# Moving the end of a softplus from VectorE to TensorE and ScalarE, and reordering the row, in a Mamba block

**Trace summary.** One profiled execution on the slowest core, in us unless ns is written; L12 is line 12 of the kernel. 1 busy time (PEld: TensorE's weight loads), 2 busy tenths in 40 slices (PEclk: granted clock), 3 DMA queues, 4 the chain that ended last, 5 costly groups with the idle time before them and its releaser, 6 DMA issues.

```text
span 3625.4 us, 63634 instructions
## 1 busy us (share of the span) xinstructions
PE 2995.0 (83%) x19452; PEld 1934.9 (53%) x19452; DVE 3360.8 (93%) x2581; ACT 2935.2 (81%) x6460; POOL 3305.9 (91%) x1669
## 2 busy tenths in 40 slices
PE   6678888888888888888888888888888888888876
PEld 3445555555555555555555555555555555555544
DVE  0599999999999999999999999999999999999996
ACT  4788888888888888888888888888888888878774
POOL 0599999999999999999999999999999999989996
PEclk8789999999999899999989999999999999999988
DMA  7555555555655555655555555555555555555431
GB/s 223 160 172 165 173 170 170 163 175 167 178 160 173 174 161 173 178 160 174 172 167 168 176 162 177 171 163 177 164 173 175 164 166 173 171 155 174 144 114 58
DMA packets 277564, 601.38 MB, mean 166 GB/s; under 512 B 27025, under 2 KB 93841, under 8 KB 277234
## 3 DMA queue, kind: packets, MB, share of 16 engines
q1 hardware_dynamic: 277234, 597.27, 55.0%
HBM read 477.89 MB, written 119.28 MB: 165 GB/s over the span
## 4 chain that ended last, share of the span: by engine, by line
POOL 51%; issue 33%; DVE 8%; PE 3%; ACT 1%; DMA 1%; POOLq 1%; SPq 0%; DVEq 0%; ACTq 0%
POOL h L1051 34%; POOL dbu L1060 9%; POOL dbu_third L1069 4%; POOL dtx L1076 4%; DVE h L942 3%; DVE ps_dbu L932 2%; DVE h L963 2%; DVE h L975 1%; POOLq L245 1%; PE ps_sum L542 1%; DMA xs_rows<-xs 1%; DMA xsh<-xs_rows 0%; PE ps_in L461 0%; PE ps_zo L554 0%; PE ps_in L488 0%
## 5 line engine op out<-in xcount | busy, mean ns | idle before, releaser
L1051 POOL TENSOR_TENSOR h<-h,c_bc 128x1024 f32<-128x1024 f32 x1024 | 2400.3, 2360 | 171.6 <-DVE h L963 100.7
L773 ACT ACTIVATE dec<-rep,a_neg 128x256 f32<-128x256 f32 x2816 | 1192.9, 496 | 226.2 <-DVE h L942 224.9
L942 DVE TENSOR_TENSOR_SCAN h<-dec,ps_dbu 128x1024 f32<-128x1024 f32 x512 | 1169.4, 2284 | 42.9 <-ACT dec L773 1.4
L542 PE MATMUL ps_sum<-h,fold 128*32 128x256 f32 x8192 | 694.2, 412 | 558.2 <-POOL h L1051 557.2
L932 DVE TENSOR_TENSOR ps_dbu<-rep,ps_b 128x1024 f32<-128x1024 f32 (+1 forms) x768 | 875.4, 1140 | 30.7 <-DVE h L975 0.5
L542 PEld LDWEIGHTS ps_sum<-h,fold 128*32 128x32 f32 x8192 | 165.6, 111 | 941.0 <-POOL h L1051 784.7
L525 PE MATMUL ps_zo<-xz,w_in 128*128 128x256 f32 x2048 | 643.6, 469 | 1.3 <-issue 1.3
L1060 POOL TENSOR_TENSOR dbu<-rep,b_bc 128x1024 f32<-128x1024 f32 x256 | 605.3, 2364 | 0.0
L802 ACT ACTIVATE ps_dbu<-rep,a_neg 128x256 f32<-128x256 f32 x1024 | 447.0, 468 | 193.7 <-DVE h L963 162.7
L975 DVE TENSOR_TENSOR_SCAN h<-ps_dbu,dbu 128x512 f32<-128x512 f32 x512 | 593.8, 1201 | 7.5 <-ACT ps_dbu L802 6.7
L525 PEld LDWEIGHTS ps_zo<-xz,w_in 128*128 128x128 f32 x2048 | 456.6, 234 | 186.7 <-issue 115.1
(11 more groups left out here) (92 smaller groups left out, 2631.7 us busy)
## 6 DMA issues: line engine op xcount, KB each, us to landing
rep<-dtx_rows SPq DMA_DIRECT2D x512, 512.0 KB, 4.7
dtx_rows<-dtx SPq DMA_DIRECT2D x512, 128.0 KB
xs_rows<-xs SPq DMA_DIRECT2D x128, 262.0 KB, 2.3
xsh<-xs_rows SPq DMA_DIRECT2D x128, 262.0 KB, 3.5
xsh<-xs_rows SPq DMA_DIRECT2D x128, 261.5 KB, 4.3
xsh<-xs_rows SPq DMA_DIRECT2D x128, 261.0 KB, 5.1
xsh<-xs_rows SPq DMA_DIRECT2D x128, 260.5 KB, 5.8
x_ln<-x SPq DMA_DIRECT2D x32, 512.0 KB, 6.2
```

Source lines behind the costliest of these rows:

```text
L542: last = nc.tensor.matmul(ps_y[j * CB:(j + 1) * CB, a * T:(a + 1) * T], fold[:, :], h[:, i % NH, j, :], start=False, stop=(n == QN - 1))
L773: last = nc.scalar.activation(dec[:, n, j, :], rep[:, k, 0, j, :], ACT.Exp, scale=a_neg[:, 2 * m + k, j, n:n + 1])
L942: v.tensor_tensor_scan(h[:, n, :, :].rearrange("p c t -> p (c t)"), dec[:, n, :, :].rearrange("p c t -> p (c t)"), ps_dbu[:, :], 0.0, ALU. ...
L1051: nc.gpsimd.tensor_tensor(hb, hb, c_bc[:, par, n, :][:, None, :].to_broadcast([P, NB, T]), ALU.mult).then_inc(s_hc, 1)
```

**Starting point.**

| what | before |
|---|---|
| time, median of 3 (lowest to highest) | 3632.36 us (3630.53 to 3634.55) |
| profiled execution | 3627.26 us, span 3625.4 us |
| VectorE (DVE) busy | 3360.8 us, 93% |
| GpSimd (POOL) busy | 3305.9 us, 91% |
| TensorE (PE) busy | 2995.0 us, 83% |
| ScalarE (ACT) busy | 2935.2 us, 81% |
| granted TensorE clock, mean | 0.922 |

**Task.**

```python
ada = silu(c) @ ada_w.T + ada_b                      # shift, scale, gate for each sequence
xn  = layernorm(x) * (1 + scale) + shift
x_in, z = split(xn @ in_proj_w.T)                    # 1024 channels each
u   = silu(causal_conv4(x_in) + conv_b)
dt_r, B, C = split(u @ x_proj_w.T)                   # 64, 16, 16
dt  = softplus(dt_r @ dt_proj_w.T + dt_proj_b)
for t in range(128):                                 # a scan, for each channel and state
    h = h * exp(dt[t] * A) + (dt[t] * u[t]) * B[t]
    y[t] = sum_n(h * C[t])
y   = (y + u * D_param) * silu(z)
out = x + gate * (y @ out_proj_w.T)
```

**Patch.** The sum max(v, 0) + sp leaves VectorE (make_dt). ScalarE takes the positive part by Relu into a new tile pos, TensorE adds pos and sp in PSUM by matmuls with the identity (softplus_sum), and ScalarE copies the sum to dtx (dt_out). dt_proj, softplus and the sum move to the row's beginning. ScalarE's list is reordered: the third decays of chunk 0 go to the beginning of the row itself, normalize and keep_for_z go to the end of row 0, and the second decays of chunk 1 stand before the last decays of chunk 0 in rows 1 and 3 and behind dt_out in rows 0 and 2. On GpSimd the half term third_input_term and dt times u (make_xdt) move up by a few places.

```diff
@@ -114,6 +114,7 @@
         b_bc = sb("b_bc", [P, 2, 2, T])
         c_bc = sb("c_bc", [P, 2, QN, T])
         sp = sb("sp", [P, 2 * T])
+        pos = sb("pos", [P, 2 * T])
         dtx = sb("dtx", [P, 2, 2 * T])
         rep = sb("rep", [P, 2, 2, NB, T])
         sz = sb("sz", [P, 2 * T])
@@ -211,6 +212,8 @@
         s_abs = sem("softplus_abs")
         s_e = sem("softplus_exp")
         s_l = sem("softplus_log")
+        s_relu = sem("softplus_positive_part")
+        s_soft = sem("softplus_sum")
         s_dt = sem("dt_ready")
         s_xdt = sem("xdt_ready")
         s_dtz = sem("dt_starts_marked")
@@ -470,7 +473,7 @@
                     pe.wait_ge(s_mod, 2)
                 need(pe, s_xsh, 16 * TAPS * (M + 1))
                 need(pe, s_u, 2 * M)
-                need(pe, s_dt, M - 3 if isinstance(M, int) and M < NP + 2 else all_of(M - 4, NP * G))
+                need(pe, s_dt, all_of(M - 3, NP * G))
                 for a in (0, 1):
                     for q in range(Q):
                         last = nc.tensor.matmul(
@@ -503,12 +506,23 @@
                 M = NP * g + m
                 if m == 0:
                     need(pe, s_xd, g + 1)
-                need(pe, s_u, 2 * (M + 4) if isinstance(M, int) and M < 2 else all_of(2 * (M + 5), NC * G))
+                need(pe, s_u, all_of(2 * (M + 4), NC * G))
                 need(pe, s_dt, M)
                 for a in (0, 1):
                     last = nc.tensor.matmul(ps_dt[:, a * T:(a + 1) * T], w_dt[:, (2 * m + a) * P:(2 * m + a + 1) * P],
                                             xdbl[:, par, :], start=True, stop=True)
                 last.then_inc(s_dtp, 1)
+
+            def softplus_sum(g, par, m):
+
+                M = NP * g + m
+                need(pe, s_l, M + 1)
+                need(pe, s_relu, M + 1)
+                for a in (0, 1):
+                    cols = slice(a * T, (a + 1) * T)
+                    nc.tensor.matmul(ps_dt[:, cols], ident[:, :], pos[:, cols], start=True, stop=False)
+                    last = nc.tensor.matmul(ps_dt[:, cols], ident[:, :], sp[:, cols], start=False, stop=True)
+                last.then_inc(s_soft, 1)
 
             def in_proj_z(g, par, m, a):
                 M = NP * g + m
@@ -594,21 +608,24 @@
             pe.wait_ge(s_padded, 1)
 
             def step(g, par, m):
+                if not filling(g):
+                    item(g, par, m, 2, dt_proj)
                 item(g, par, m, 0, in_proj_z, 0)
                 item(g, par, m, 0, skip, 0)
                 item(g, par, m, 0, sum_states, 0)
+                if not filling(g):
+                    item(g, par, m, 2, softplus_sum)
                 item(g, par, m, 0, in_proj_z, 1)
                 item(g, par, m, 0, sum_states, 1)
+                item(g, par, m, 7, in_proj_x, 0)
                 if not filling(g):
                     item(g, par, m, 6, convolve)
-                item(g, par, m, 7, in_proj_x, 0)
                 item(g, par, m, 0, sum_states, 2)
                 item(g, par, m, 7, in_proj_x, 1)
                 if m == 1 and begins(g + 2):
                     transpose_gate()
                 if filling(g):
                     item(g, par, m, 6, convolve)
-                item(g, par, m, 2, dt_proj)
                 if exists(g - 1):
                     out_proj(g - 1, 1 - par, m)
                 item(g, par, m, 0, sum_states, 3)
@@ -647,6 +664,7 @@
                     x_proj(0, 0, 1)
                     dt_proj(0, 0, 0)
                     transposes(1, 0)
+                    softplus_sum(0, 0, 0)
                     transposes(1, 1)
                     in_proj_x(1, 1, 0, 0)
                     in_proj_x(1, 1, 0, 1)
@@ -655,6 +673,7 @@
                     in_proj_x(1, 1, 1, 1)
                     convolve(1, 1, 0)
                     dt_proj(0, 0, 1)
+                    softplus_sum(0, 0, 1)
                 if m == 3:
                     spread_b(0, 0, 0)
                     spread_b(0, 0, 1)
@@ -762,6 +781,14 @@
                 nc.scalar.activation(sp[:, :], sp[:, :], ACT.Exp, scale=-1.0).then_inc(s_e, 1)
                 need(act, s_e, M + 1)
                 nc.scalar.activation(sp[:, :], sp[:, :], ACT.Ln, bias=1.0).then_inc(s_l, 1)
+                nc.scalar.activation(pos[:, :], ps_dt, ACT.Relu).then_inc(s_relu, 1)
+
+            def dt_out(g, par, m):
+
+                M = NP * g + m
+                need(act, s_dts, 64 * M)
+                need(act, s_soft, M + 1)
+                nc.scalar.activation(dtx[:, 0, :], ps_dt, ACT.Copy).then_inc(s_dt, 1)
 
             def decays(g, par, m, k, n):
 
@@ -833,20 +860,29 @@
             act.wait_ge(s_aneg, 1)
 
             def step(g, par, m):
-                if m == 0 and exists(g + 2):
-                    normalize(g + 2)
-                if m == 0 and exists(g + 1):
-                    keep_for_z(g + 1, 1 - par)
-                if m == 1 and exists(g + 2):
-                    modulate(g + 2, 1)
                 if m == 1 and begins(g + 2):
                     act.wait_ge(s_ada_mm, 2)
                     ada_row(2)
+                if filling(g):
+                    if m == 0:
+                        normalize(g + 2)
+                    if m == 1:
+                        modulate(g + 2, 1)
+                item(g, par, m, 0, decays, 0, 2)
+                if not filling(g) and m == 1 and exists(g + 2):
+                    modulate(g + 2, 1)
                 item(g, par, m, 0, decays, 1, 0)
                 if m == 2 and exists(g + 1):
                     xdbl_out(g + 1, 1 - par)
-                item(g, par, m, 0, decays, 1, 1)
+                if not filling(g):
+                    item(g, par, m, 2, softplus)
+                if m in (1, 3):
+                    item(g, par, m, 0, decays, 1, 1)
                 item(g, par, m, 0, last_decays, 0)
+                if not filling(g):
+                    item(g, par, m, 2, dt_out)
+                if m in (0, 2):
+                    item(g, par, m, 0, decays, 1, 1)
                 item(g, par, m, 0, decays, 1, 2)
                 if filling(g):
                     item(g, par, m, 7, conv_input)
@@ -859,16 +895,18 @@
                     nc.scalar.preload_act_table_set("natural_log_exp_and_others")
                 if not filling(g):
                     item(g, par, m, 7, conv_input)
-                item(g, par, m, 2, softplus)
-                item(g, par, m, 1, decays, 0, 0)
                 item(g, par, m, 0, third_decays)
                 if exists(g - 1):
                     apply_gate(g - 1, m)
                 item(g, par, m, 0, last_decays, 1)
-                item(g, par, m, 1, decays, 0, 1)
+                item(g, par, m, 1, decays, 0, 0)
+                if m == 0 and not filling(g) and exists(g + 2):
+                    normalize(g + 2)
                 if exists(g - 1):
                     copy_result(g - 1, 1 - par, m)
-                item(g, par, m, 1, decays, 0, 2)
+                if m == 0 and exists(g + 1) and not filling(g):
+                    keep_for_z(g + 1, 1 - par)
+                item(g, par, m, 1, decays, 0, 1)
                 if m == 2 and exists(g + 3):
                     mean_of(g + 3)
                 if m == 3 and exists(g + 3):
@@ -892,19 +930,20 @@
                     xdbl_out(0, 0)
                     softplus(0, 0, 0)
                     modulate(1, 0)
+                    dt_out(0, 0, 0)
                     modulate(1, 1)
                     conv_input(1, 1, 0)
                 if m == 2:
                     conv_input(1, 1, 1)
                     silu_alone(1, 1, 0)
                     softplus(0, 0, 1)
+                    dt_out(0, 0, 1)
                     mean_of(2)
                 if m == 3:
                     decays(0, 0, 0, 0, 0)
                     decays(0, 0, 0, 0, 1)
                     conv_input(1, 1, 2)
                     silu_alone(1, 1, 1)
-                    decays(0, 0, 0, 0, 2)
                     rstd_of(2)
 
             over_groups(act, step, fill)
@@ -913,13 +952,6 @@
         @block.vector
         def _(dve):
             v = nc.vector
-
-            def make_dt(g, par, m):
-                M = NP * g + m
-                need(dve, s_dts, 64 * M)
-                need(dve, s_l, M + 1)
-                v.scalar_tensor_tensor(out=dtx[:, 0, :], in0=ps_dt, scalar=0.0, in1=sp[:, :],
-                                       op0=ALU.max, op1=ALU.add).then_inc(s_dt, 1)
 
             def input_terms(g, par, m, k, n):
                 s = NC * g + 2 * m + k
@@ -1023,20 +1055,12 @@
                         item(g, par, m, -1, gate_y)
                     item(g, par, m, 0, scan_unit, k, 1)
                     item(g, par, m, 0, input_terms, k, 2)
-                    if k == 1:
-                        item(g, par, m, 2, make_dt)
                     item(g, par, m, 0, scan_third, k, 0)
                     item(g, par, m, 0, scan_third, k, 1)
                     item(g, par, m, 0, scan_last, k, 0)
```

(16 more changed lines are left out.)

**Effect.** The edit cost 4.9% of the run time.

The changed kernel takes 3806.77 us (median; 3804.19 to 3817.3) against 3631.45 us: 1.0491 times the time before, 95% interval 1.0473 to 1.0508. It is slower, by about 175 us. The forecast was 3710 us, range 3610 to 3780.

A forecast was written before the change was run, and what follows sets the result against it. VectorE was taken to bound the steady part, at 27.0 us a row. Per group, 4.6 + about 0.5 us lost less 2.7 won gave 2.4 us slower, some 77 us over 32 groups: 3710 us, range 3610 to 3780.

The forecast's parts named there:

- taking VectorE's step away saves 0.68 us a row: VectorE's last step of softplus: removing it saves 0.68 us a row, 2.7 us a group of four rows.
- ScalarE's list in row 1 makes VectorE 4.6 us late: Row 1, chunk 0's last scan: 6.7 us more ScalarE work, less 2.1 us idle, makes last decays 4.6 us late.
- rows 0 and 3 may lose another 0.5 us each at the same place: Rows 0 and 3, with rstd_of and mean_of in the same ScalarE stretch: perhaps 0.5 us more lost each, an estimate.
- The forecast's sum: Per group of four rows: 4.6 + about 0.5 us lost, 2.7 won, so 2.4 us slower; some 77 us over 32 groups.
- TensorE hides its four matmuls a row in its waits for GpSimd: TensorE gets four matmuls a row and hides them in its waits for GpSimd; the sum has no term for them.

**Why the prediction was wrong.**

The forecast was slower by some 77 us, 3710 us, because ScalarE's longer list in row 1 would make VectorE wait. Slower was right, and so was that cause. The size was not: the kernel took 3807 us, as a second cause was put at nothing, that TensorE comes late.

**The main cause.** The new order of the instruction lists makes VectorE wait for ScalarE, about 7 us in each group of four rows. There are two parts. In row 1, ScalarE has 15.7 us of unbroken work ahead of the last decays of chunk 0, where it had 9.6 us of work and 2.1 us of idle time, and VectorE waits 3.5 us. And TensorE's list now has, near the head of the rows, instructions that wait for ScalarE (the sum for Relu, in row 2 dt_proj for xdbl_out), so that TensorE reaches out_proj late; ScalarE's gate behind it (apply_gate) and the last decays of chunk 1 come late in their turn. With three places in the lists changed and all work kept, the kernel took 3679 us, so at least 128 of the 175 us come from where the work stands in the lists. With the sum put back on VectorE the order alone took 3722 us, 91 us above before, nearly all of it in row 1. With the sum moved in the old order the kernel took 3661 us, 30 above. These two make 121 us; the other 54 come only when the moved work stands in the new order.

The Trainium skill, in "Trainium Architecture — The Big Picture", section "Inside one NeuronCore", states that each engine has its own instruction stream and that the engines synchronize only through semaphores. The trace agrees: the engines work on apart until one waits for another, and an instruction that waits holds what stands behind it in its list. The 2.27 us that dt_proj waited for xdbl_out were followed by TensorE's unbroken work to the end of out_proj, and ScalarE stood 1.79 us at the gate for that, 18 us later; with xdbl_out made first, row 2's waits were all but gone.

**That taking VectorE's step away saves 0.68 us a row: mis-sized.** It saves 0.39. VectorE's timeline before and after, at the place where the step stood:

```profile
1825.61 0.69 DVE L932 TENSOR_TENSOR ps_dbu<-rep,ps_b 128x512 f32<-128x512 f32 x1
1826.21 0.68 DVE L921 SCALAR_TENSOR_TENSOR dtx<-ps_cvdt,sp 128x512 f32<-128x512 f32 x1
1826.81 1.21 DVE L963 TENSOR_TENSOR_SCAN h<-dec,ps_dbu 128x512 f32<-128x512 f32 x1
```

```profile
1788.37 0.69 DVE L964 TENSOR_TENSOR ps_dbu<-rep,ps_b 128x512 f32<-128x512 f32 x1
1789.18 1.22 DVE L995 TENSOR_TENSOR_SCAN h<-dec,ps_dbu 128x512 f32<-128x512 f32 x1
```

From the input term to the scan that needs it took 1.20 us with the step between them and takes 0.81 without. The scan needs the product, so now there is a gap of 0.12 us; the step had filled this gap, and had overlapped both its neighbours by 0.08 to 0.09 us. For a group that is 1.6 us, not 2.7, and for the 128 rows 50 us at most, not 87.

**That ScalarE's list in row 1 makes VectorE 4.6 us late: right in place and mechanism, somewhat too large.** It was 3.5 us. The stretch got 6.1 us more work and not 6.7, since an instruction of ScalarE often started about 0.1 us before the recorded end of the one ahead, so the last decays come 4.0 us later. Counted from the end of the last decays before, VectorE itself reaches that scan after 13.0 us where it was 12.8; this and a margin of 0.1 to 0.2 us that ScalarE had before make up the rest. That this error and the one in the saving, 1.1 us a group each, cancel is luck.

**That rows 0 and 3 may lose another 0.5 us each at the same place: not there.** They lose 0.0 and 0.2 us at chunk 0. The forecast's sum also counted 0.5 us once, where 0.5 in each of two rows is 1.0; with that it would have come to about 3725 us.

**That TensorE hides its four matmuls a row in its waits for GpSimd: the step that failed.** The four take 2.0 us (eight instructions in the trace) and stand at a place where TensorE has to wait for Relu first; over 2000 us its waits for GpSimd fell from 307.7 to 88.9 us, and 199.5 us of waits for ScalarE came in their place. Rows 0 and 2 wait at chunk 1, and row 2 a little at chunk 0: 0.9 + 1.9 + 0.6 = 3.4 us a group that the sum had none of.

In row 2 it is the wait and not the work: with xdbl_out first that row's waits went from 2.5 to 0.1 us and the kernel took 3755 us, with every matmul kept. The wait also cost clock. Behind it eight matmuls took 3.23 us, with the granted clock down to 0.50; the same number took 1.89 us at 1.00. With xdbl_out first the first eight took 1.8 us as well. In row 0 this is not shown. With the sum one place later on TensorE its wait for Relu went from 78.5 to 0.6 us in 2000 us and the kernel took 3762 us, but row 0's wait only from 0.9 to 0.6 us. With the sum back on VectorE and the order kept, row 0's last scans wait for nothing, so a part stays with the moved work, on TensorE or on ScalarE; no run parts the two.

The forecast's sum with the measured sizes: 3.5 + 3.4 + 0.2 for the last scans and some 0.4 for the third scans and the rest, less 1.6, is 5.9 us a group, against 5.8 measured.

**What fell on the way.** Two theories about single places did not hold by themselves. Moving the second decays of row 1 behind dt_out left the time at 3805 us, though the wait it was aimed at fell from 3.5 to 1.9 us; the second chunk of the same row then waited 1.1 us, with ScalarE standing at the gate for TensorE. Moving the gate behind the last decays took 3789 us: row 2 became 2.2 us shorter, but rows 0 and 3 longer by 1.2 and 0.8, and in row 0 VectorE waited for TensorE's sums directly. There the view of waits had named ScalarE while TensorE was late behind it. And the moved work isn't free even in the old order: 30 us instead of a gain, since Relu makes the third unit's decays 0.5 to 0.7 us late in two rows of four and row 0 waits 0.9 us at its first chunk. Whether some order keeps the 50 us of gain was not tried.

**What to carry to other kernels.**

Where one engine is full and waits for nothing, every other engine's in-order list has deadlines, and what counts is the work between two deadlines, not the busy share: ScalarE was at 81% and had 2.1 us of room in the stretch that took 6.1 us more. Before putting an instruction at the head of a list, look for what it waits for and for what stands behind it; a wait that moves from "behind GpSimd" to "behind the engine that will wait for me" costs twice, and here TensorE's matmuls behind such a wait ran at half the clock as well. When a fix removes its wait and not its time, look at who takes over: limits that lie close together need all their fixes. Here one gave 1 us by itself, two others 45 and 52, and the three together 128.

**What was not expected of the hardware.**

Here an instruction of VectorE between two dependent ones cost less than its duration: 0.39 of 0.68 us. The Trainium skill, in "VectorE: DVE Perf Modes", section "The DRAIN you can't avoid", states that a next instruction doesn't start until the pipe is empty, that one that isn't held starts earlier, and that a semaphore between the operations cost nothing extra in its measurement. In this trace an instruction that does not need the one in front of it started 0.09 us before that one's recorded end (1826.21 against 1825.61 + 0.69), which agrees with the earlier start, and one that needs it started 0.12 us after (1789.18 against 1788.37 + 0.69). So the two cases differ here by 0.21 us. Whether the semaphore or the need for the result makes the difference, this trace doesn't tell.
